# A transformer layer on eight cores: AV five tiles behind the scores, six weight pieces in flight, merge sums behind the square

### What is the reference?

```python
qkv = jnp.einsum('btc,fc->btf', x, w_qkv)          # q, k, v: 16 heads of 64
scores = jnp.einsum('bhqd,bhkd->bhqk', q, k) * hs ** (-0.5)
p = jax.nn.softplus(scores)
p = p * p
p = p * causal
attn = p / (jnp.sum(p, axis=-1, keepdims=True) + 1e-09)
out = jnp.einsum('bhqk,bhkd->bhqd', attn, v)
x = _layernorm(x + jnp.einsum('bto,co->btc', out, w_proj) + b_proj)
...
scale = jnp.max(jnp.abs(w)) / 127                   # per tensor, W_fc and W_proj
wq = jnp.clip(jnp.round(w / scale), -128, 127) * scale
base = jnp.einsum('bsi,oi->bso', x, wq) + b
lora = jnp.einsum('bsr,or->bso', jnp.einsum('bsi,ri->bsr', x, A), B)
h = base + 2.0 * lora                               # fc, then gelu, then proj
...
x = _layernorm(x + ffn(x))
```

### Which lines change?

Three edits. AV runs five tiles behind the scores instead of three, with six `a_ph` buffers instead of four; the room for them comes from `a_lo2`, now half as wide, with the low-rank rows folded onto two groups of partitions. In the pass for the maxima (pieces 0 to 63) the weight pieces rotate over six buffers instead of three, three of which are slots of `g_x`; each is loaded again as soon as its user has been queued. The attention bias, which used one of these slots, is loaded and split in window 4, after the maxima, into a place of its own. In the merges, the sum on VectorE is held back and queued behind the next square, or before its bank is taken or the next merge starts; the merges are put at steps 2 and 5 of a chain instead of 3 and 6.

```diff
-        a_ph = at("a_ph", 4 * 1024, BF16, R3 + 8192)
+        a_ph = at("a_ph", 6 * 1024, BF16, R3 + 8192)
...
-        a_lo2 = at("a_lo2", 4096, BF16, R3 + 28672)
+        a_lo2 = at("a_lo2", 2048, BF16, R3 + 32768)
...
-            k_b32 = P.dma("sync", msem("b32"), lambda E: E.dma_start(
-                out=g_b32[64:67, :], in_=d_bo.broadcast_to([3, C])))
-            after_ticks(8, lambda: split_bias(k_b32))
+            k_b32 = lambda: P.dma("sync", msem("b32"), lambda E: E.dma_start(
+                out=g_b32[64:67, :], in_=d_bo.broadcast_to([3, C])), waits=am_tok)
+            late_bias.append(lambda: split_bias(k_b32()))
...
+        held = []
+
+        def evacuate(bank=None):
+
+            while held and (bank is None or any(b == bank for b, _ in held)):
+                held.pop(0)[1]()
+
         def take_bank():
             i = bank_i[0] % 2
+            evacuate(i)
...
-        w_free = [None, None, None]
+        w_free = [None] * 6
+        w_busy = [False] * 6
+        w_next = [0]
+
+        def w_slot(k):
+
+            return k % 6 if k < 64 else k % 3
+
+        def w_tile(k):
+            sl = w_slot(k)
+            return a_w[:, sl * 1024:(sl + 1) * 1024] if sl < 3 else g_x[:, (sl - 2) * 1024:(sl - 1) * 1024]
...
         def w_take(k):
-            for i in range(k, k + 2):
-                w_load(i)
-            after_ticks(2, lambda: w_load(k + 2))
-            return (k % 3) * 1024
+            w_fill(k)
+            after_ticks(2, w_fill)
+            return w_tile(k)
+
+        def w_fill(upto=None):
+
+            while w_next[0] < len(w_src) and not w_busy[w_slot(w_next[0])]:
+                if upto is not None and w_next[0] > upto:
+                    return
+                w_load(w_next[0])
+                w_next[0] += 1
+            assert upto is None or w_next[0] > upto
...
         def merge_half(m):
 
+            evacuate()
...
-            tb = P.op("vector", lambda E: E.scalar_tensor_tensor(
-                a_wb[:, sl * 1024 + hf * 512: sl * 1024 + (hf + 1) * 512],
-                z, MAGIC, ps, ALU.subtract, ALU.add), waits=[tp, wz_tok[i], wb_st[sl]])
-            bank_free[bi] = tb
-            if hf == 1:
-                w_free[(69 + i) % 3] = tb
+            z = w_tile(70 + i)[:, hf * 512:(hf + 1) * 512]
+
+            def add():
+                tb = P.op("vector", lambda E: E.scalar_tensor_tensor(
+                    a_wb[:, sl * 1024 + hf * 512: sl * 1024 + (hf + 1) * 512],
+                    z, MAGIC, ps, ALU.subtract, ALU.add), waits=[tp, wz_tok[i], wb_st[sl]])
+                bank_free[bi] = tb
+                if hf == 1:
+                    finish(tb)
+
+            def finish(tb):
+                w_done(70 + i, tb)
...
+            held.append((bi, add))
+
         def merge_some(cc):
 
-            if cc not in (3, 6):
+            if cc not in (2, 5):
...
-        for u in range(NU + 3):
+        for u in range(NU + 5):
...
             if 2 <= u <= NU + 1:
                 emit_square(u - 2)
+            evacuate()
             run_due()
...
-            if u >= 3:
-                emit_av(u - 3)
+            if u >= 5:
+                emit_av(u - 5)
```

More of the change, by code:

```diff
@@ L177, in build_program @@
         a_K = at("a_K", 2 * 2048, BF16, R3)
-        a_ph = at("a_ph", 4 * 1024, BF16, R3 + 8192)
-        a_nd = at("a_nd", 2 * 1024, F32, R3 + 16384)
-        a_bc = at("a_bc", 1024, F32, R3 + 24576)
-        a_lo2 = at("a_lo2", 4096, BF16, R3 + 28672)
+        a_ph = at("a_ph", 6 * 1024, BF16, R3 + 8192)
+        a_nd = at("a_nd", 2 * 1024, F32, R3 + 20480)
+        a_bc = at("a_bc", 1024, F32, R3 + 28672)
+        a_lo2 = at("a_lo2", 2048, BF16, R3 + 32768)
         a_w = at("a_w", 3 * 1024, F32, R4)
@@ L186, in build_program @@
         a_nd2 = at("a_nd2", 1024, F32, R6)
+        g_b3 = at("g_b3", 1024, BF16, R3 + 28672)
         a_lo1 = at("a_lo1", 1024, BF16, R7)
@@ L260, in build_program @@
         k_bo = []
+        late_bias = []
         def load_late():
[L264 to L267, removed]
+            for h in range(2):
+                k_lo.append(P.dma("gpsimd", msem(f"afc{h}"), lambda E, h=h: E.dma_start(
+                    out=a_lo1[64 * h:64 * h + 16, :], in_=d_afc)))
+                k_lo.append(P.dma("gpsimd", msem(f"apj{h}"), lambda E, h=h: E.dma_start(
+                    out=a_lo2[64 * h + 32:64 * h + 48, :], in_=d_apj[:, h * 2048:(h + 1) * 2048])))
             k_wo.append(P.dma("gpsimd", msem("wo"), lambda E: E.dma_start(out=a_wo[:, :], in_=d_wo)))
-            k_b32 = P.dma("sync", msem("b32"), lambda E: E.dma_start(
-                out=g_b32[64:67, :], in_=d_bo.broadcast_to([3, C])))
-            after_ticks(8, lambda: split_bias(k_b32))
+            k_b32 = lambda: P.dma("sync", msem("b32"), lambda E: E.dma_start(
+                out=g_b32[64:67, :], in_=d_bo.broadcast_to([3, C])), waits=am_tok)
+            late_bias.append(lambda: split_bias(k_b32()))
         def split_bias(k_b32):
@@ L285, in split_bias @@
             t = sub(b, b, g_bm16[64:67, :], [t])
-            t = cast(a_lo1[64:67, :], b, [t])
-            t = cast(a_lo1[64:66, :], g_bm16[64:66, :], [t])
-            t = cast(a_lo1[64:65, :], g_b16[64:65, :], [t])
+            t = cast(g_b3[64:67, :], b, [t])
+            t = cast(g_b3[64:66, :], g_bm16[64:66, :], [t])
+            t = cast(g_b3[64:65, :], g_b16[64:65, :], [t])
             k_bo.append(t)
@@ L421, in build_program @@
         for i in range(4):
-            w_src.append((d_bfcT[:, i * 1024:(i + 1) * 1024], 0, 16))
-        w_src.append((d_bpjT, 32, 16))
+            w_src.append((d_bfcT[:, i * 1024:(i + 1) * 1024], 64 * (i // 2), 16))
+        for h in range(2):
+            w_src.append((d_bpjT, 64 * h + 32, 16))
         for i in range(64):
@@ L426, in build_program, with w_done @@
         w_tok = {}
-        w_free = [None, None, None]
+        w_free = [None] * 6
[6 more added lines that the diff above has]
+            return a_w[:, sl * 1024:(sl + 1) * 1024] if sl < 3 else g_x[:, (sl - 2) * 1024:(sl - 1) * 1024]
         def w_load(k):
-            if k >= len(w_src) or k in w_tok:
-                return
             src, p0, pn = w_src[k]
-            sl = k % 3
+            sl = w_slot(k)
+            w_busy[sl] = True
             w_tok[k] = P.dma("sync", msem(f"w{sl}"), lambda E: E.dma_start(
-                out=a_w[p0:p0 + pn, sl * 1024:(sl + 1) * 1024], in_=src),
-                waits=[w_free[sl], k_xT[(0, 3)]])
+                out=w_tile(k)[p0:p0 + pn, :], in_=src), waits=[w_free[sl], k_xT[(0, 3)]])
         def w_take(k):
-            for i in range(k, k + 2):
-                w_load(i)
-            after_ticks(2, lambda: w_load(k + 2))
-            return (k % 3) * 1024
+            w_fill(k)
[8 more added lines that the diff above has]
+            assert upto is None or w_next[0] > upto
+        def w_done(k, tok):
+            w_free[w_slot(k)] = tok
+            w_busy[w_slot(k)] = False
         def do_absmax(i):
@@ L446, in do_absmax @@
             am_tok[0] = P.op("vector", lambda E: E.tensor_reduce(
-                g_am[:, i:i + 1], a_w[:, o:o + 1024], AX, ALU.max,
+                g_am[:, i:i + 1], o, AX, ALU.max,
                 apply_absolute_value=True), waits=[w_tok[i]])
-            w_free[i % 3] = am_tok[0]
+            w_done(i, am_tok[0])
         am_tok = [None]
@@ L482, in do_lora @@
             if i < 4:
-                dst, p0, c = a_lo2[0:16, i * 1024:(i + 1) * 1024], 0, 2
-            else:
-                dst, p0, c = a_lo1[32:48, :], 32, 3
+                p0, c = 64 * (i // 2), 2
+                dst = a_lo2[p0:p0 + 16, (i % 2) * 1024:(i % 2 + 1) * 1024]
+            else:
+                p0, c = 64 * (i - 4) + 32, 3
+                dst = a_lo1[p0:p0 + 16, :]
             t = P.op("vector", lambda E: E.tensor_scalar(
-                dst, a_w[p0:p0 + 16, o:o + 1024], g_scl[p0:p0 + 16, c:c + 1], None, ALU.mult),
+                dst, o[p0:p0 + 16, :], g_scl[p0:p0 + 16, c:c + 1], None, ALU.mult),
                 waits=[w_tok[k], scl_tok[0]])
-            w_free[k % 3] = t
+            w_done(k, t)
             lo_tok[0] = t
@@ L501, in quant_round @@
                 return
-            k = 69 + i
-            o = w_take(k)
-            z = a_w[:, o:o + 1024]
+            k = 70 + i
+            z = w_take(k)
             wz_tok[i] = P.op("vector", lambda E: E.tensor_scalar(
@@ L509, in merge_half @@
         def merge_half(m):
+            evacuate()
             i, hf = divmod(m, 2)
-            wt, sl, o = i // 32, i % 2, ((69 + i) % 3) * 1024
+            wt, sl = i // 32, i % 2
             if m == 0:
@@ L519, in merge_half @@
                 cc = (i % 4) * 2 + hf
-                lt, rt = a_lo1[0:16, cc * 128:(cc + 1) * 128], a_lo2[0:16, (i // 4) * 512:(i // 4 + 1) * 512]
+                p0 = 64 * (i // 16)
+                lt, rt = a_lo1[p0:p0 + 16, cc * 128:(cc + 1) * 128], a_lo2[p0:p0 + 16, (i // 4 % 4) * 512:(i // 4 % 4 + 1) * 512]
             else:
```

(31 more changed lines are left out.)

### What did one profiled run look like?

The page is one execution under the profiler, slowest core; times in us unless marked ns, Lnnn a source line. Parts: engine busy times, 40 slices in busy tenths (PEclk is TensorE's granted clock), DMA queues, the critical chain, the costliest instruction groups (busy, mean ns, idle before and its releaser), DMA issues.

```text
span 2097.0 us, 26757 instructions; the slowest of 8 cores (2086.1 to 2097.0 us)
## 1 busy us (share of the span) xinstructions
PE 1918.7 (91%) x8724; PEld 761.2 (36%) x8898; DVE 1003.3 (48%) x1621; ACT 853.7 (41%) x1026; POOL 372.6 (18%) x483
## 2 busy tenths in 40 slices
PE   6897996897899999999868899999999999999998
PEld 2332332232333333322223344444444444444443
DVE  2586887875778677788757522020111111010202
ACT  2474665774433566677634420403131222213130
POOL 1121212221134221122212121010111101010201
PEclk9998998998999999999979999999999999999999
DMA  8556555456488544344396572020202020110101
GB/s 143 131 144 132 147 153 143 110 121 141 120 216 223 132 107 121 98 131 128 125 242 175 177 236 91 0 91 10 86 15 71 30 71 31 52 59 21 60 11 50
DMA packets 117886, 227.86 MB, mean 109 GB/s; under 512 B 59269, under 2 KB 59525, under 8 KB 115048
## 3 DMA queue, kind: packets, MB, share of 16 engines
q1 hardware_dynamic: 108904, 194.51, 30.9%
q0 software_dynamic: 8848, 31.63, 9.1%
HBM read 181.70 MB, written 58.98 MB: 115 GB/s over the span
## 4 chain that ended last, share of the span: by engine, by line
PE 76%; DMA 8%; DVE 8%; issue 5%; ACT 1%; POOL 1%; SPq 0%; DVEq 0%; POOLq 0%; ACTq 0%
PE ps_s L962 21%; PE ps_f L1014 10%; PE ps_a L1014 10%; PE ps_f L368 9%; PE ps_a L751 8%; PE ps_s L707 6%; PE ps_f L649 5%; PE ps_f L392 4%; DVE a_ph L733 2%; DMA a_bc<-recscr 2%; DVE a_QO L812 2%; PE ps_f L524 2%; DMA g_den<-a_nd 1%; DMA a_w<-wpF 1%; ACT a_ph L718 1%
## 5 line engine op out<-in xcount | busy, mean ns | idle before, releaser
L718 ACT ACTIVATE a_ph<-ps_s 128x1024 bf16<-128x1024 f32 (+1 forms) x576 | 559.8, 976 | 463.3 <-PE ps_s L707 461.2
L969 ACT ACTIVATE b_h<-ps_s,g_bfc,g_scl 128x512 bf16<-128x512 f32 x256 | 198.8, 777 | 645.6 <-PE ps_s L962 645.6
L962 PE MATMUL ps_s<-b_xT,b_Wfc 128*128 128x512 bf16 x2006 | 442.2, 379 | 2.2
L751 PE MATMUL ps_a<-a_ph,a_V 128*65 128x512 bf16 (+3 forms) x1280 | 347.6, 360 | 81.9 <-DVE a_ph L733 53.1
L733 DVE TENSOR_TENSOR a_ph<-a_ph 128x1024 bf16<-128x1024 bf16 (+1 forms) x576 | 380.7, 685 | 31.9 <-ACT a_ph L718 19.1
L368 PE MATMUL ps_f<-a_xT,a_wqk 128*128 128x512 bf16 x974 | 294.8, 396 | 37.5 <-DMA a_xT<-xT 17.5
L1019 DVE SCALAR_TENSOR_TENSOR g_x<-ps_a,g_scl,g_x 128x512 f32<-128x512 f32 x32 | 24.0, 751 | 569.1 <-PE ps_a L1014 569.1
L962 PEld LDWEIGHTS ps_s<-b_xT,b_Wfc 128*128 128x128 bf16 x2048 | 200.7, 98 | 242.5 <-issue 1.5
L725 POOL TENSOR_TENSOR a_ph<-a_ph,g_mask 128x256 bf16<-128x256 bf16 x256 | 200.6, 801 | 483.7 <-ACT a_ph L718 482.8
L707 PE MATMUL ps_s<-a_QO,a_K 64*128 64x512 bf16 (+3 forms) x1280 | 223.4, 362 | 2.7 <-ACT a_QO L378 2.5
L1014 PE MATMUL ps_a<-b_Wp,b_h 128*128 128x512 bf16 x1004 | 223.1, 379 | 1.2 <-ACT b_h L969 0.2
(11 more groups left out here) (57 smaller groups left out, 917.7 us busy)
## 6 DMA issues: line engine op xcount, KB each, us to landing
a_w<-wfc SPq DMA_DIRECT2D x64, 512.0 KB, 5.6
a_w<-wpF SPq DMA_DIRECT2D x64, 512.0 KB, 4.7
a_bc<-recscr SPq DMA_DIRECT2D x64, 256.0 KB, 4.6
g_x<-x SPq DMA_DIRECT2D x32, 512.0 KB, 4.3
x1scr<-g_x SPq DMA_DIRECT2D x32, 512.0 KB, 5.1
g_x<-x1scr SPq DMA_DIRECT2D x32, 512.0 KB, 3.2
out<-g_x SPq DMA_DIRECT2D x32, 512.0 KB, 2.6
a_wqk<-wqk POOLq DMA_DIRECT2D x16, 512.0 KB, 7.6
```

Of the source, the lines that this page charges most:

```text
L718: s_read[sl] = P.op("scalar", lambda E: E.activation(dst, src, AF.Softplus, scale=HS ** -0.5), waits=[tok, ph_av[q]])
L751: tok = P.op("tensor", lambda E, c0=c0, n=n, off=off, x0=x0, hd=hd, fin=fin: E.matmul(ps_a[0:65, hd * 512 + c0: hd * 512 + c0 + n], V4[:, ...
L962: tok = P.op("tensor", lambda E, cc=cc, c0=c0: E.matmul(ps, b_Wfc[:, c0:c0 + 128], b_xT[:, (g % 2) * 4096 + cc * 512:(g % 2) * 4096 + (cc ...
L969: h_tok[(g, f)] = P.op("scalar", lambda E: E.activation(b_h[:, f * 512:(f + 1) * 512], ps, AF.Gelu, bias=g_bfc[:, f:f + 1], scale=g_scl[:, ...
```

### How long did it take before?

| | before |
|---|---|
| median of 3 runs | 2100.75 us (2099.97 to 2371.36) |
| the profiled execution, its own time | 2098.54 us |
| its span on the slowest core | 2097.0 us (cores: 2086.1 to 2097.0) |
| TensorE busy with matmuls | 1918.7 us (91%) |
| VectorE busy | 1003.3 us (48%) |
| ScalarE busy | 853.7 us (41%) |
| mean granted TensorE clock, by core | 0.967 to 0.974 of full speed |

### Did it help?

The edit hardly moved the run time (-0.32%).

| | before | after |
|---|---|---|
| median | 2102.46 us (11 runs, 2097.75 to 2371.36) | 2094.92 us (11 runs, 2091.76 to 2361.41) |
| ratio after / before, 95% interval | | 0.9968 [0.9958, 0.9979] |
| span of the slowest core, profiled | 2097.0 us | 2094.6 us |

The change makes the kernel 0.3% faster, about 7 us, where 37 us had been forecast. Executions in which one die ran at a lower clock are left out of all ratios.

The account below looks back on a forecast made before the run. The prediction took TensorE as what should set the pace in attention (105 to 525 us). From 2100.75 us it took 30 for the early stretches and 9 for the merges, and added 2 for side costs: 2064 us, range 2036 to 2092.

Parts of the forecast that it names:

- the bank comes free no sooner: Merges from 480 us on: the sum queued behind a square no longer holds it up; 9 of 27 us credited.
- The early term: Attention, 105 to 525 us: less TensorE idle time (27 us in excess) and fuller clock (some 20 us); 30 of 47 credited.
- The mechanism: VectorE, 50 to 480 us: a maximum waits for its weight piece, so squares and AV come late; 38.9 us wait for squares.
- six pieces in flight: Weight pieces for the maxima: six in flight remove most of the wait, two more tiles of slack much of the rest.
- The side cost: Bias split waits for its own load on VectorE, and each group's norm starts two tiles later: about 2 us lost.
- The rival that the prediction named: Later norms starve the output projection and VectorE blocks on the bias load, gaps move: 2110 us; no chance of its own.
- Its other half: VectorE blocks on the attention bias load, so gaps move rather than close; part of the 2110 us case, no separate size.
- The clock term: TensorE, 105 to 525 us: 258 us of work at clock about 0.905 would at 0.98 take some 20 us less.

### Why was the prediction wrong?

It forecast 2064 us (2036 to 2092) as 2100.75 - 30 - 9 + 2: 30 us won up to about 500 us, where shorter waits and a fuller clock were expected, 9 won around the merges, 2 lost on later norms and the bias load. The kernel takes 2094.92 us, ratio 0.9968 [0.9958, 0.9979].

**The main cause: the merge edit costs about 19 us, where the prediction credited it with 9.** These 28 us are nearly all of the 30 by which the gain fell short. With this edit alone undone (the merge sum queued on VectorE at once, merges at steps 3 and 6 of a projection) and the rest of the change kept, the kernel took 2078.65 us, ratio to before 0.9873 [0.984, 0.9905]. The difference of the ratios is 0.0095, or 20 us; read at equal points of the work it is 18.6 us: the last matmul ends 25.2 us earlier than in before without the edit, and 6.6 with it. (Such a difference to before, at the start of a window of the work, is called the lead below.)

**Where it failed as an argument.** The prediction said that a sum behind the square "no longer holds that square up, but the bank comes free no sooner", and still credited 9 of the 27 us that TensorE waited around the merges. The first half was right but worth little. AV's wait for squares, before and after, from 480 to 1160 us:

```profile
L751 PE MATMUL ps_a<-a_ph,a_V 128*65 128x512 bf16 (+2 forms) x718 | 192.6, 357 | 16.6 <-DVE a_ph L733 9.2 <-DVE a_nd L766 5.7 <-issue 0.6
```

```profile
L795 PE MATMUL ps_a<-a_ph,a_V 128*65 128x512 bf16 (+3 forms) x688 | 184.7, 358 | 7.1 <-DVE a_ph L777 3.5 <-DVE a_nd L810 1.6 <-ACT a_nd L807 1.0
```

In windows 7 to 13, where most merges are, that wait was 3.0 us in before, on the mean of the cores, so the edit had no more than that to save there. The second half put the price at nothing: the bank comes free later. From the end of a merge matmul to the start of its sum it takes 0.43 us in before, 0.50 with the merge edit undone and 0.79 with it (mean of the 128 merges and the 8 cores). TensorE waits for that, because the next projection needs the bank: with the edit, against the edit undone, the projections wait 16.5 against 10.9 us for sums in windows 7 to 13, and the merge matmul 20.3 against 11.1 us for evictions. VectorE's wait for the merge matmul did fall, from 79.4 to 22.8 us (480 to 1160 us, slowest core), but that was idle time of an engine for whose squares TensorE hardly waited. In the changed kernel the timeline shows a late sum (start, length in us, engine, line, operation, count, and idle time before it with its releaser):

```profile
888.44 2.99 POOL L769 TENSOR_TENSOR a_ph<-a_ph,g_mask 128x256 bf16<-128x256 bf16 x4 [1.28 <-ACT a_ph L762]
...
889.47 0.39 PE L561 MATMUL ps_f<-a_lo,a_lo 16*128 16x512 bf16 x1
...
889.84 1.88 DVE L777 TENSOR_TENSOR a_ph<-a_ph 128x1024 bf16<-128x1024 bf16 x2 [1.88 <-POOL a_ph L769]
...
890.66 0.60 PE L380 MATMUL ps_f<-a_xT,a_wqk 128*128 128x512 bf16 x2
...
891.63 0.68 DVE L566 SCALAR_TENSOR_TENSOR a_wb<-a_w,ps_f 128x512 bf16<-128x512 f32 x1
...
892.46 0.38 PE L380 MATMUL ps_f<-a_xT,a_wqk 128*128 128x512 bf16 x1 [1.19 <-DVE a_wb L566]
```

The merge matmul ends at 889.86 us. The sum needs nothing else, but it starts 1.77 us later, at 891.63, behind two squares, before the first of which VectorE had idled 1.88 us for GpSimd's mask; and the projection waits 1.19 us for the bank. The first square stands ahead of the sum in either order, the second only because the sum is held; it takes about 0.94 us, half of the two.

**A step that was left out: where the merge stands.** The prediction said nothing of the move from steps 3 and 6 to 2 and 5. The merge matmul writes into the bank that the projection before it has just left, and after two steps that bank is often not evicted yet. Its waits, mostly for evictions of V, K and Q, rose from 13.1 to 23.8 us (480 to 1160 us, slowest core). The two parts separate: with the sum queued at once and the early steps kept the kernel took 2086.91 us, ratio 0.9909 [0.9882, 0.9936]; with the steps put back and the sum still held 2098.08 us, 0.9967 [0.9948, 0.9987], since at step 6 the held sum is one matmul away from the next use of its bank. Holding costs about 19 us in windows 7 to 13 at the old steps (22.4 against 3.7 us lost) and 7 at the new ones (18.0 against 10.6); the early step costs 7 without holding (10.6 against 3.7).

**The early term was right in size, in part by luck, and only partly for its reason.** Credited were 30 us, out of 27 us of idle time and 20 of clock counted from 105 us on; the lead at window 7 (495 us in before) is 31.3 us. But 13.7 us of it are there when window 1 begins, at 118 us: TensorE idles 9.2 us less in window 0 (12.1 to 2.9, mean of the cores), and one hole of 7.94 us that is gone had ended at 103.85 us, before the stretches that the sum counted. Only 17.6 us are won from there to window 7. The merge edit, whose merges start in window 5, had by then taken 5: without it the lead at window 7 is 36.2 us. What the clock returned was little: between the first scores and window 7 the kernel gains 30.3 us, and TensorE's idle time there fell by 24.9 (67.5 to 42.6 us, mean of the cores), which leaves 5 us for the clock and all else.

The mechanism, a maximum that waits for its weight piece with squares queued behind it, is in the trace of before:

```profile
95.05 1.02 ACT L718 ACTIVATE a_ph<-ps_s 128x1024 bf16<-128x1024 f32 x1 [0.59 <-PE ps_s L707]
101.89 1.22 DVE L446 TENSOR_REDUCE g_am<-a_w 128x1 f32<-128x1024 f32 x1 [10.78 <-DMA a_w<-wfc]
103.03 0.68 DVE L733 TENSOR_TENSOR a_ph<-a_ph 128x1024 bf16<-128x1024 bf16 x1
```

All softplus output was there by 96.07 us, but the square starts at 103.03, behind the maximum. The Trainium skill, page "Perfetto Trace Analysis", section "DVE / Act Engine Instruction", puts a wait queue and an execution FIFO in front of the engine; this trace agrees, with a maximum that waits 10.78 us and a ready square behind it.

But "six pieces in flight" is not what removes most of the waits. With three buffers again the lead at window 7 was 26.3 us, so the six are worth 5; with AV three tiles behind again it was 19.1, so the lag is worth 12; and with both put back, 14.2 us remained. These belong mainly to the refill rule, which loads a buffer again two tiles after a piece is taken, if its user has been queued. The prediction gave that rule no term. That they belong to it is inferred from what is left of the diff there and from VectorE's wait for pieces in windows 0 to 6 (23.5 us before, 4.8 with it, mean of the cores); the rule was not run by itself, and some 2 us may come from the bias split, which moved to window 4. And AV's wait for squares fell (38.9 to 7.4 us from 50 to 480 us, slowest core) mostly by the lag: with AV three tiles behind again and six buffers it was still 27.6 us in windows 0 to 6, where before had 35.6 and the changed kernel 7.4 (mean of the cores).

**The side cost was too small.** Later norms and the bias load were put at 2 us. Window 14 and what follows lose 6.7 us; with AV three tiles behind they lose 3.3, so the lag costs 3 us at the end, where the output projection waits for norms. The rival that the prediction named, later norms that starve the output projection, is real but small: its waits for norms in window 14 are 23.4 us, against 13.6 in before (mean of the cores). Its other half, VectorE blocked on the bias load, does not show: VectorE waited 1.4 us for it.

**What the later AV is worth stays partly open.** With it taken back and the merge edit in place, the kernel took 2097.89 us, ratio 0.9971 [0.9949, 0.9994], as fast as the changed one: its 12 us of lead at window 7 are given back, 9 of them in windows 7 to 13, where the held sums cost more beside it. With the merge edit undone the changed kernel's lead is kept (32.5 us at window 14), but AV three behind was not run there.

### What carries over to other kernels?

Before moving work in an in-order queue to spare an engine a wait, look for who waits for that engine: 57 us less waiting of VectorE for the merge matmul bought nothing, because TensorE waited for the work that was moved back and hardly for the work that was moved forward. A buffer that two users take in turns wants its last reader early in the queue and its next writer late; each of the two moves here went the other way. And when one change has several parts, compare the traces at equal points of the work: the total of 7 us hides 31 us won and 25 given back.

### What did the runs show of the hardware?

The clock term was the least certain. TensorE's records of before show how idle time and clock go together. Core 4, three stretches (length, busy us and instructions of PE, PEld, DVE, ACT, POOL, then clock, DMA share, GB/s) and the matmul that ended the idle time:

```profile
92.00:99.00 7.00, 3.92 (x19) 1.33 (x17) 0.00 (x0) 3.05 (x4) 0.00 (x0) 1.00 1.00 136
99.00:104.00 5.00, 0.15 (x1) 0.18 (x2) 2.11 (x3) 0.00 (x0) 0.00 (x0) 0.70 0.78 297
104.00:111.00 7.00, 7.00 (x25) 2.19 (x25) 5.87 (x11) 3.20 (x5) 0.00 (x0) 0.73 0.31 76
```

```profile
103.85 1.03 PE L751 MATMUL ps_a<-a_ph,a_V 128*65 128x512 bf16 x2 [7.94 <-DVE a_ph L733]
```

After 7.94 us of idle time the matmuls go on at a mean clock of 0.73: 25 of them in 7.00 us. In the changed kernel the stretch 92 to 99 us has no hole, 35 matmuls and a clock of 1.00:

```profile
92.00:99.00 7.00, 7.00 (x35) 2.69 (x34) 6.57 (x11) 4.44 (x6) 0.00 (x0) 1.00 0.89 208
```

The clock records of all eight kernels hold the two levels 1.0 and 0.5 only, so a mean between them is a mixture. The Trainium skill, page "TensorE: Matmul & The Clock Gate", Part 1, names the same two levels for the gate, 2.4 and 1.2 GHz, and the traces agree. From the first scores to window 7 the time at half clock, mean of the cores, fell from 64.4 to 37.1 us; at half clock half the time is lost, so at most 27.3 / 2 = 14 us of the 31 us lead came from the clock. By the idle time, an estimate too, it was about 5 us: of the 30.3 us gained there, 24.9 were idle time of TensorE. The prediction had seen up to 20 us of clock. Whether a given drop would have come without the idle time ahead of it was not tried.
